# A Mamba-style mixer with an FFN gate on eight cores: the first two and the last two steps of a software pipeline rebuilt

### What is the reference?

```python
xn = layernorm(x)                                    # (4, 256, 512)
# mixer: 128 heads of 64, 8 groups, state size 128, chunks of 32
zxbcdt = xn @ in_proj_w.T                            # gate, xBC, dt
xBC = silu(causal_conv4(xBC) + conv_b);  x, B, C = split(xBC)
dt = softplus(dt + dt_bias);  Adt = -exp(A_log) * dt
# equal to, over all earlier tokens j of the sequence, per head:
y[i] = sum_j (C[i] . B[j]) * exp(cum[i] - cum[j]) * dt[j] * x[j] + D * x[i]   # cum = cumsum(Adt)
y = y * silu(gate);  y = y * rsqrt(mean(y*y per group) + eps) * norm_w
s = y @ out_proj_w.T
g = silu(ffn(xn))                                    # (silu(xn Wg) * (xn Wu)) Wd, ternary weights with scales
out = x + s * g
```

### What does the change do?

Steps 2 to 14 keep their order. At the start the sync queue issues all 15 ring items without the wait, with the small parameters between them, and the FFN's output scale row moves to step 4; the two halves of the input are normalised separately. The step sizes stay by head: `a_dt` is one vector operation per half, and the running sum is one scan; dt, a_dt of the earlier tokens and the sums then go through four transposes and one copy. The decays of the first 8 heads are read from PSUM, where `first_rows` puts the sums by products with a broadcast column of the identity; only heads 8 to 15 of the first group come through DRAM. VectorE makes the low part of item 3 alone; GpSimd makes the others. Signals of B/C blocks and of x blocks are counted separately. At the end steps 15 to 17 are one hand-ordered sequence over units 13, 14 and 15. The last unit uses four PSUM banks for its transposes, makes high and low parts tile by tile with a signal for each, and the last group's output product goes into two banks of 256 columns, each added and stored by itself.

```diff
+FIRST_DIRECT = 8
+BY_VECTOR = (3,)
...
-    return n < 4
+    return n in BY_VECTOR
...
+        def turned(u, tokens):
+
+            if u < UNITS - 1:
+                return pt
+            return px[0] if tokens is prev else px[1]
+
+        last_y_turned = (pt, pg, px[0], px[1])
+        last_out = (po[:, 0:HID // 2], pbc[:, 0:HID // 2])
...
-                weights(0)
-                for n in step_items(0):
+                for n in range(3):
                     weights(n)
+                sp.dma_start(flat(cw), conv_w).then_inc(convp_in, 16)
+                sp.dma_start(cb[:, :], conv_b).then_inc(convp_in, 16)
+                for n in range(3, 8):
+                    weights(n)
+                sp.dma_start(d_row[:, :], d_in.partition_broadcast(P)).then_inc(row_in, 16)
+                sp.dma_start(nw[:, :], norm_w).then_inc(nw_in, 16)
+                weights(8)
                 ffn_scale(0)
+                for n in range(9, 12):
+                    weights(n)
                 ffn_scale(1)
-
-                ahead = step_items(1)
-                for n in ahead[0:6]:
+                for n in range(12, NRING):
                     weights(n)
-                sp.wait_ge(rows_stored, 16)
-                decay_rows(0)
...
-                sp.wait_ge(total_done, 1)
-                sp.dma_start(out, oacc[:, :]).then_inc(stored, 16)
-                sp.wait_ge(stored, 16)
+                for half in range(2):
+                    cs = slice(half * HID // 2, (half + 1) * HID // 2)
+                    sp.wait_ge(total_done, half + 1)
+                    sp.dma_start(out[:, cs], oacc[:, cs]).then_inc(stored, 16)
+                sp.wait_ge(stored, 32)
...
+                def last_y_high():
+
+                    act.wait_ge(out_mm, 2 * (UNITS - 1))
+                    for t in range(UT):
+                        at = (UNITS - 1) * UT + t
+                        act.wait_ge(yt_mm, UNITS + t)
+                        act.activation(yh[:, t, :], last_y_turned[t][:, 0:P], ACT.Copy,
+                                       scale=nw[:, at:at + 1]).then_inc(last_yh_done, 1)
...
+                def first_exponents():
+
+                    act.wait_ge(dt_done, 1)
+                    act.wait_ge(rows_mm, 1)
+                    for h in range(FIRST_DIRECT):
+                        last = act.activation(lm[0][:, h, :], (po, pyo)[h // 4][:, h % 4 * OWN:(h % 4 + 1) * OWN], ACT.Relu,
+                                              bias=cum[:, h:h + 1], scale=-1.0)
+                    last.then_inc(under, 1)
...
+                def first_decays():
+
+                    act.wait_ge(under, 1)
+                    part = lm[0][:, 0:FIRST_DIRECT, :]
+                    act.activation(part, part, ACT.Exp, scale=-1.0).then_inc(decay, 1)
...
+                def last_y_low():
+                    for t in range(UT):
+                        at = (UNITS - 1) * UT + t
+                        dve.wait_ge(last_yh_done, t + 1)
+                        dve.scalar_tensor_tensor(yl[:, t, :], last_y_turned[t][:, 0:P], nw[:, at:at + 1],
+                                                 yh[:, t, :].bitcast(F32), ALU.mult, ALU.subtract).then_inc(last_yl_done, 1)
...
+                def total():
+
+                    dve.wait_ge(yrstd_done, G)
+                    dve.wait_ge(rest_done, 2)
+                    dve.wait_ge(sq_done, UNITS)
+                    for half in range(2):
+                        cs = slice(half * HID // 2, (half + 1) * HID // 2)
+                        dve.wait_ge(out_mm, 2 * UNITS - 1 + half)
+                        dve.scalar_tensor_tensor(square[:, cs], last_out[half], rs[:, G - 1:G], yf[:, cs],
+                                                 ALU.mult, ALU.mult).then_inc(evac, 1)
+                        dve.wait_ge(evac, G + half)
+                        dve.tensor_tensor(oacc[:, cs], oacc[:, cs], square[:, cs], ALU.add).then_inc(total_done, 1)
...
-                def cumulated():
-                    dve.wait_ge(sums_mm, 1)
-                    dve.tensor_copy(cum_rows[:, :], pyo[:, 0:OWN]).then_inc(rows_done, 1)
-                    dve.wait_ge(sums_mm, 2)
-                    dve.tensor_copy(cum[:, :], pyp[:, 0:NH]).then_inc(cum_done, 1)
...
+                def steps():
+
+                    dve.wait_ge(soft, 3)
+                    dve.scalar_tensor_tensor(dt_t[:, :], dt_t[:, :], 0.0, ez[:, :], ALU.max, ALU.add).then_inc(dtt_done, 1)
+                    dve.wait_ge(dtt_done, 1)
+                    dve.wait_ge(ea_done, 1)
+                    dve.tensor_scalar(adt_t[:, own], dt_t[:, own], ea_col[:, 0:1], -1.0, ALU.mult, ALU.mult).then_inc(adt_done, 1)
+                    dve.tensor_scalar(dt_t[:, prev], dt_t[:, prev], flag[:, 0:1], None, ALU.mult).then_inc(dtt_done, 1)
+                    dve.wait_ge(const_done, 5)
+                    dve.wait_ge(adt_done, 1)
+                    dve.tensor_tensor_scan(cum_rows[:, :], one[:, 0:1].broadcast_to([P, OWN]), adt_t[:, own], 0.0,
+                                           ALU.mult, ALU.add).then_inc(rows_done, 1)
+                    dve.wait_ge(dtt_done, 2)
+                    dve.tensor_scalar(adt_t[:, prev], dt_t[:, prev], ea_col[:, 0:1], -1.0,
+                                      ALU.mult, ALU.mult).then_inc(adt_done, 1)
+
+                def steps_by_token():
+
+                    dve.wait_ge(dt_tr, 1)
+                    dve.tensor_copy(flat(by_token), pt[:, :]).then_inc(dt_done, 1)
...
-                s, b, c = UNITS, UNITS - 1, UNITS - 2
-                scale_prev(c)
-                add_own(c)
-                add_prev(c)
-                gated(c)
-                decayed_gram(b)
-                y_low(c)
-                x_dt_prev(b)
-                x_dt_own(b)
-                skip(b)
-                ffn(s - FFN_FROM)
-
-                c = UNITS - 1
-                scale_prev(c)
+                        add_group(c // 2)
+
+                u, v, w = UNITS - 1, UNITS - 2, UNITS - 3
+                add_own(w)
+                scale_prev(w)
+                add_prev(w)
+                grams(v // 2)
+                gated(w)
+                conv(block_of(u, 0))
+                y_low(w)
+                decayed_gram(v)
+                x_dt_prev(v)
+                ffn(UNITS - 1 - FFN_FROM)
+                y_variance(w // 2)
+                x_dt_own(v)
+                skip(v)
+                conv(block_of(u, 1))
+                add_own(v)
+                scale_prev(v)
+                ffn(UNITS - FFN_FROM)
+                add_prev(v)
+                gated(v)
+                add_group(w // 2)
+                x_dt_own(u)
+                x_dt_prev(u)
                 ffn_scaled()
-                add_own(c)
-                add_prev(c)
-                gated(c)
-                y_low(c)
+                decayed_gram(u)
+                skip(u)
+                y_low(v)
+                scale_prev(u)
+                add_own(u)
+                add_prev(u)
+                gated(u)
+                y_variance(u // 2)
+                last_y_low()
                 residual()
-                y_variance(c // 2)
-                add_group(c // 2)
+                total()
...
+                def put_half(u, half):
+
+                    for t in range(UT):
+                        if u == UNITS - 1:
+                            pe.wait_ge(last_yl_done, t + 1)
+                        hi, lo = item("o", u, t // 2)
+                        ws = slice(t % 2 * HID + half * HID // 2, t % 2 * HID + (half + 1) * HID // 2)
+                        for m, (a, w) in enumerate(((yh, hi), (yl, hi), (yh, lo))):
+                            last = pe.matmul(last_out[half], a[:, t, :], w[:, ws],
+                                             start=u == UNITS - 2 and t == 0 and m == 0,
+                                             stop=u == UNITS - 1 and t == UT - 1 and m == 2)
+                    last.then_inc(out_mm, 1)
+
+                def last_outs(u):
+
+                    if u == UNITS - 2:
+                        pe.wait_ge(yl_done, u + 1)
+                        pe.wait_ge(evac, G - 1)
+                        pe.wait_ge(f_free, FFN_ITEMS)
+                    put_half(u, 0)
+                    put_half(u, 1)
...
-                def decay_sums():
-                    pe.wait_ge(adt_done, 1)
-                    pe.matmul(pyo[:, 0:OWN], adt[:, 1, :], mask[:, :], start=True, stop=True).then_inc(sums_mm, 1)
-                    pe.matmul(pyp[:, 0:NH], mask[:, :], adt[:, 1, :], start=True, stop=True)
-                    pe.matmul(pyp[:, NH:2 * NH], later[:, :], adt[:, 0, :], start=True, stop=True).then_inc(sums_mm, 1)
+                    pe.transpose(pt[:, NH:2 * NH], dt_t[:, own], ident[:, :])
+                    pe.transpose(pt[:, 2 * NH:3 * NH], adt_t[:, prev], ident[:, :])
+                    pe.transpose(pt[:, 3 * NH:4 * NH], cum_rows[:, :], ident[:, :]).then_inc(dt_tr, 1)
+
+                def suffix_sums():
```

(104 more changed lines are left out.)

374 lines of the change are left out of this document (213 added, 161 removed).

### What does the profiler show before the change?

How to read it: one execution, slowest core, us unless ns; L and a number is a source line. 1 busy time by engine, 2 the same in 40 slices (tenths; PEclk the granted TensorE clock), 3 DMA queues, 4 the chain that set the end, 5 groups by cost and what they waited for, 6 DMA issues and landing times.

```text
span 347.2 us, 7475 instructions; the slowest of 8 cores (339.1 to 347.2 us)
## 1 busy us (share of the span) xinstructions
PE 303.3 (87%) x2182; PEld 261.2 (75%) x2182; DVE 248.4 (72%) x518; ACT 268.7 (77%) x500; POOL 242.1 (70%) x126
## 2 busy tenths in 40 slices
PE   0557699969999999999999999998999899984865
PEld 0547688749788988988898879896989698963543
DVE  2642758467797889697969795878677858889562
ACT  0426799992998989798979898979987998792320
POOL 1105509994399939993999579976998499959300
PEclk9998699978999999999999999999999999998786
DMA  4986899999999598979998996479667965000000
GB/s 101 279 132 242 249 295 319 303 318 264 353 236 331 176 277 285 305 288 220 335 348 265 297 349 200 173 241 388 176 231 204 365 216 187 0 2 1 0 2 30
DMA packets 20919, 77.99 MB, mean 225 GB/s; under 512 B 2832, under 2 KB 4368, under 8 KB 19472
## 3 DMA queue, kind: packets, MB, share of 16 engines
q1 hardware_dynamic: 17856, 65.81, 60.3%
q0 software_dynamic: 1728, 11.01, 10.1%
q10 hardware_dynamic: 1296, 0.70, 1.1%
HBM read 77.18 MB, written 0.33 MB: 223 GB/s over the span
## 4 chain that ended last, share of the span: by engine, by line
PE 62%; DMA 14%; ACT 8%; issue 6%; DVE 5%; SPq 3%; ACTq 0%; DVEq 0%; POOL 0%; POOLq 0%
PE p_x L935 22%; PE p_o L966 11%; DMA w_raw<-in_w_items 10%; PE p_g L952 6%; PE p_bc L918 5%; PE p_y_own L1017 4%; PE p_bc L1035 4%; DMA ffn_w<-in_up_t 3%; PE p_t L980 3%; PE p_y_prev L1006 3%; ACT L447 3%; SPq L285 2%; PE p_t L987 2%; ACT y_hi L455 2%; PE p_bc L1047 2%
## 5 line engine op out<-in xcount | busy, mean ns | idle before, releaser
L343 POOL TENSOR_TENSOR w_lo<-w_raw,w_hi 128x1024 fp32r<-128x1024 f32 x94 | 229.2, 2464 | 77.0 <-ACT w_hi L428 76.4
L428 ACT ACTIVATE w_hi<-w_raw 128x1024 fp32r<-128x1024 f32 (+1 forms) x97 | 98.1, 1051 | 10.7 <-DMA w_raw<-in_w_items 10.7
L641 DVE SCALAR_TENSOR_TENSOR x_conv<-p_x,conv_cols,x_conv 128x255 f32<-128x255 f32 (+2 forms) x192 | 77.6, 473 | 12.4 <-ACT x_conv L439 12.0
L935 PE MATMUL p_x<-xn_hi,w_hi 128*128 128x256 f32 x256 | 75.7, 296 | 5.2 <-DVE x_conv L641 5.2
L935 PE MATMUL p_x<-xn_hi,w_lo 128*128 128x256 f32 x256 | 74.2, 290 | 0.0
L935 PE MATMUL p_x<-xn_lo,w_hi 128*128 128x256 f32 x256 | 74.1, 290 | 0.0
L935 PEld LDWEIGHTS p_x<-xn_hi,w_hi 128*128 128x128 f32 x256 | 51.0, 199 | 6.2 <-issue 5.4
L935 PEld LDWEIGHTS p_x<-xn_lo,w_hi 128*128 128x128 f32 x256 | 50.8, 199 | 0.3
L935 PEld LDWEIGHTS p_x<-xn_hi,w_lo 128*128 128x128 f32 x256 | 50.8, 198 | 0.0
L439 ACT ACTIVATE x_conv<-p_x,conv_bias,conv_cols 128x256 f32<-128x256 f32 x64 | 32.5, 563 | 11.5 <-PE p_x L935 11.5
L470 ACT ACTIVATE decay<-decay,cum 128x128 f32<-128x128 f32 x128 | 38.3, 391 | 1.8 <-DMA decay<-cum_rows_dram 1.8
(11 more groups left out here) (122 smaller groups left out, 532.0 us busy)
## 6 DMA issues: line engine op xcount, KB each, us to landing
w_raw<-in_w_items SPq DMA_DIRECT2D x104, 512.0 KB, 10.5
decay<-cum_rows_dram SPq DMA_DIRECT2D x8, 1024.0 KB, 7.7
ffn_w<-in_gate_t POOLq DMA_DIRECT2D x4, 896.0 KB, 9.7
ffn_w<-in_up_t POOLq DMA_DIRECT2D x4, 896.0 KB, 9.7
ffn_w<-in_down_t POOLq DMA_DIRECT2D x3, 1024.0 KB, 8.6
ffn_scale<-in_gate_s SPq DMA_DIRECT2D x4, 224.0 KB, 13.0
ffn_scale<-in_up_s SPq DMA_DIRECT2D x4, 224.0 KB, 6.2
x_tok<-in_x SPq DMA_DIRECT2D x2, 256.0 KB, 4.6
```

The source lines that it names most:

```text
L343: pool.tensor_tensor(lo_ring[n % NRING][:, cs], raw(n), whi[PLACE[n] % NSPLIT][:, cs].bitcast(F32), ALU.subtract).then_inc(lo_pool, 1)
L428: act.activation(whi[PLACE[n] % NSPLIT][:, cs], raw(n), ACT.Copy).then_inc(w_hi_done, 1)
L641: dve.scalar_tensor_tensor(dst[:, s:], src[:, 0:n - s], cw[:, col, TAPS - 1 - s:TAPS - s], dst[:, s:], ALU.mult, ALU.add).then_inc(taps, 1)
L935: last = pe.matmul(bank[:, t * T:(t + 1) * T], w[:, ks], a[:, k, :], start=k == 0 and m == 0, stop=k == KH - 1 and m == 2)
```

### How long did it take before?

| what | value |
|---|---|
| time, median of 3 runs | 349.49 us (348.85 to 351.55) |
| profiled execution, its own time | 348.75 us |
| span of the slowest core (of all cores) | 347.2 us (339.1 to 347.2) |
| TensorE (PE) busy | 303.3 us, 87% |
| ScalarE (ACT) busy | 268.7 us, 77% |
| VectorE (DVE) busy | 248.4 us, 72% |
| GpSimd (POOL) busy | 242.1 us, 70% |
| DMA moved | 77.99 MB, mean 225 GB/s |

### What did the forecast say?

The prediction took TensorE to bound the middle, from 100 to 300 us, so time saved at the start or end reaches the total. It summed 349.5 - 9 (start) - 7 (end) = 333 us, range 325 to 341 us.

### Did it help?

Change in run time: -5.9%.

| | before | after |
|---|---|---|
| time, median of 4 runs each | 350.23 us (348.85 to 351.55) | 330.49 us (328.08 to 333.51) |
| ratio, 95% interval | | 0.9414 (0.9326 to 0.9502) |
| span of the slowest core in the profiled execution | 347.2 us | 330.4 us |

The account below looks back on a forecast made before the run.

Parts of the forecast that it names:

- the end's term: At the end: overlapping the last two units, pipelining y by tiles and draining two halves should return about 7 us.
- The start's term of 9 us: First two steps finish about 9 us earlier: most of 12.1 us of idle time and waits, less some 3 us kept.
- The danger named: GpSimd, busy from 60 to 80 us, takes two more low parts and eats the early lead; chance of slower 0.04.
- The other half of the danger: Last units' reordered vector queue blocks on ScalarE some 6 us more, ending at 355 us; chance of over 1% slower 0.04.

### Why was the prediction right, and where it was off?

**The forecast as a whole held.** It said 333 us within 325 to 341, faster; the kernel takes 330.49 us, 19.7 us less than before, ratio 0.9414 (0.9326 to 0.9502). The reasoning that TensorE is busy nearly all of the time between 100 and 300 us, so that time won at either end reaches the total, was right: TensorE is busy 194.81 of these 200 us after the change (196.31 before), and with the new end alone and the new start alone the kernel took 337.3 and 340.43 us, whose ratios multiply to 0.9407.

**The main cause is the end.** The rebuilt end put alone into the kernel before saves 12.4 us, the rebuilt start alone 8.7 us. From the last x projection to the end of the span the cores take 30.1 us in the median instead of 43.4.

**The step that failed is the size of the end's term: about 7 us forecast, 12.4 measured.** It was sized from TensorE's three waits there, 4.8, 2.9 and 2.0 us, of which 7 were to come back. They did fall by 6.9 us, from 9.7 to 2.8. Left out was what such waits do to the work behind them. In the kernel before, TensorE stands 4.4 us ahead of the y transposes; then its granted clock reads 0.50 over 320 to 326 us, the lower of the two levels (1.2 and not 2.4 GHz), and matmuls of 512 columns in the gate product follow each other every 0.43 us instead of 0.24. After the wait of 2.9 us it is the same: 0.50 over 337.5 to 343 us. From first matmul to last, these two products took 4.84 and 4.83 us, and 2.60 and 2.80 us after the change: 4.3 us beyond the waits. What follows the last matmul took 3.5 us instead of 4.8. With the 6.9 us of the waits this makes 12.5 of the 14.2 us between the ends of the two slowest cores (44.3 and 30.1 us). That the clock costs time, and is not only a sign of the waits, was shown with 28 useless matmuls in the two long waits of the old end: the clock read 1.00 and the kernel became 3.3 us faster with more work (ratio 0.9906, 0.9859 to 0.9952). The Trainium skill names this, on the page "TensorE: Matmul & The Clock Gate", section "What's actually happening": an idle TensorE drops to 1.2 GHz. The trace agrees: 0.63 us per matmul there and 0.39 us once the waits were filled.

**Overlap and handing on in pieces both count, and overlap more.** With the new order of the last units kept, but the last unit handed on only as a whole, the end took 34.2 us. Pieces are then worth 4.1 us of the 13.3. The other 9.2 are what is left for the order of the last three units with the clock that it keeps up; the order was not tried by itself.

**The start's term of 9 us had the right size, but its reasons held only in part, so some of this is luck.** Alone the new start gives 8.7 us. The forecast pointed at ScalarE standing 6.85 us for a weight item while only eight are fed, with conv's first tap queued behind it. But this item is the fifth of the eight: the sync queue had asked for it by 10.4 us, before it began to hold, so the hold is not what delayed it. Putting the tap ahead of that wait, alone, left the time where it was (ratio 1.002, 0.9963 to 1.0078). Changing the order of the first transfers alone, so that this item is there in time, gave 1.8 us: then TensorE stood 4.4 and 2.1 us for the step sizes (2.2 and 1.3 before). Arrival of weights, ScalarE's queue and the step sizes limit the start by turns. Nor did all the idle time that was added up come back: from 20 to 50 us TensorE is idle 8.7 us on the slowest core before and 8.7 us on that after. What changed is that its first x projection starts at 17.4 us and not at 25.3, and that the 3.4 us of idle time from 60 to 80 us are gone; on these two cores step 2 even begins later (56.1 for 54.2 us).

**One more limit of the start was not named in the forecast: a late load.** In the kernel before, GpSimd asks for the FFN's second weights behind four low parts, at 62.15 us on the slowest core, and TensorE waits 2.84 us for them. The change asks for them at 39.57 us, and no core waits there; for the next such weights the cores then wait 0.3 to 2.2 us from 100 to 120 us (0 to 0.8 before). The wait that is gone went with the time that a core took from step 2 to the last x projection: before, the three cores that wait longest (2.8 to 3.4 us) take 246.3 to 249.6 us, the other five (0 to 1.5 us) 242.7 to 246.1. It stood in both kernels that had a part of the new start alone (up to 2.8 us with the tap ahead, 1.6 to 3.6 us with the new transfer order). Moving this load alone was not tried, so its share of the 8.7 us is open; so are those of the scan, of TensorE's order and of the ninth to fifteenth item.

**The gain of the start is not that of the latest core alone.** With the new start alone the average span fell by 7.9 us on the median core (342.5 to 334.7) and by 8.2 us on the slowest (347.2 to 339.0). The latest core's step 2 moved by 10 us (60.2 to 49.9) and the median's by 5, but a late step 2 did not set the time: before, the core that began it at 60.2 us ended at 345.4 us, 1.8 us ahead of the slowest core, which had begun it at 54.2 and then waited 2.8 us for the late load where the other waited 0.2.

**The danger named did not come.** GpSimd, busy 19.66 of 20 us from 60 to 80 us before, was to eat the lead with two more low parts. After the change it is busy 16.84 us there and TensorE 20.00. The two extra parts run at 10.7 and 13.7 us, where GpSimd had stood idle before, and those of the second unit begin at 20.4 us and not at 29.9. TensorE does wait for one low part, 5.24 us before 39.76, but that goes back to the late store of the sums. The other half of the danger, a vector queue of the last units that blocks on ScalarE for some 6 us more, did not come either: TensorE's three waits in the end fell to 2.8 us.

### What carries over to other kernels?

A wait of TensorE near the end can cost twice: its own length, and the lower clock of the matmuls behind it, as after the waits of 4.4 and 2.9 us here (after one of 1.2 us the matmuls stayed short). Size a change there from the matmul durations as well as from the waits, and try filler matmuls to see which is which. At a start where several chains are nearly equally long, one wait in the trace is no price: lift it alone first, and look at which wait takes its place. Read the waits of every queue that a change reorders, also one that was not its aim, such as the FFN load here. On eight cores check a mark against the spans: the core that reached step 2 last here was not the slowest.

### What was not expected?

The small store of the sums (64 KB) landed 1.5 to 4.3 us after its issue on the eight cores before, when the sync queue's weight items were held back, and 7.5 to 16.7 us after, when the sync queue issues its items without the hold: on the slowest core twelve of the fifteen by 15.4 us and the last three from 17.3 to 23.6, around the store at 18.78. The page "DMA: Bandwidth & Descriptors" of the Trainium skill, section "Issuing engines are not separate DMA queues", says that transfers of all queues run on the same engines and interleave. That the store came from ScalarE's queue and the items from the sync queue agrees with that and did not save it. The store also goes out some 12 us earlier than before (18.78 for 31.36 us on the slowest cores), so the items were not shown to be the only reason. On the core with 16.7 us TensorE was busy 4.76 us of 30 to 40 us, and from 40 to 50 us its granted clock was 0.50. Yet this store does not hold the median core: taking the first group's sums past DRAM altogether brought the latest core's second step from 56.1 to 52.1 us, while the median stayed (50.5 against 49.5 us).
